# Layer 0 of a two-layer attention kernel: probabilities turned in fp32, split into high and low parts on the way out of PSUM; theta keys convolved as two column strips

## The edit

The fp32 probabilities are turned as they are, into two PSUM banks used in turn. ScalarE rounds the turned tile to bf16 on the way out (`p_t`), and VectorE then subtracts that rounded part from the same PSUM tile to get the low part (`p_t_low`). GpSimd no longer makes `probs_low`. VectorE sums the value parts straight from PSUM, GpSimd multiplies by the inverse of the softmax sum, and VectorE copies the second branch's part on its own. ScalarE copies the turned tile ahead of `rgb_relu`, not behind it. The theta convolution writes its two halves to two halves of the partitions of one bank, each from 64 weight columns, where before it had 128 (the 64 twice) and two banks.

```diff
-            def conv_th(h, t, bank):
-                pe.matmul(bank[:, 0:HALF], w_th[:, :], x_rows[:, t % XR, h * HF:(h + 1) * HF, :],
-                          start=True, stop=True).then_inc(th_done, 1)
+            def conv_th(t):
+                for h in range(2):
+                    mm = pe.matmul(mc_ps[h * CI:(h + 1) * CI, 0:HALF], w_th[:, h * CI:(h + 1) * CI],
+                                   x_rows[:, t % XR, h * HF:(h + 1) * HF, :], start=True, stop=True,
+                                   skip_group_check=True)
+                mm.then_inc(th_done, 1)
...
             def turn_tile(n):
...
                 pe.wait_ge(exp_done, n + 1)
-                if n > 0:
-                    pe.wait_ge(t_act, n)
-                for k in range(BLOCKS):
-                    mm = pe.transpose(th_ps[0:KB, k * P:(k + 1) * P], high(probs[:, par, :])[:, k * FAR:k * FAR + KB],
-                                      ident16[:, :])
-                mm.then_inc(high_turned, 1)
-                pe.wait_ge(low_ready, n + 1)
-                if n > 0:
-                    pe.wait_ge(t_dve, n)
-                for k in range(BLOCKS):
-                    mm = pe.transpose(tl_ps[0:KB, k * P:(k + 1) * P], probs_low[:, par, k * FAR:k * FAR + KB],
-                                      ident16f[:, :])
-                mm.then_inc(low_turned, 1)
+                if n >= 2:
+                    pe.wait_ge(t_dve, n - 1)
+                for k in range(BLOCKS):
+                    mm = pe.transpose(t_ps[0:KB, n % 2, k * P:(k + 1) * P], probs[:, n % RP, k * FAR:k * FAR + KB],
+                                      ident[:, :])
+                mm.then_inc(turned, 1)
...
             def value_tile(n):
...
-                pe.wait_ge(t_act, n + 1)
                 pe.wait_ge(t_dve, n + 1)
                 pe.wait_ge(f_ready, n + 1)
                 if n > 0:
-                    pe.wait_ge(y_divided, n)
+                    pe.wait_ge(y_summed, n)
+                    pe.wait_ge(rgb_taken, n)
...
         @block.scalar
...
             def take_t(n):
-                act.wait_ge(high_turned, n + 1)
-                act.copy(p_t[:, n % 2, :, :], th_ps[0:KB, 0:BLOCKS * P].rearrange("p (k q) -> p k q", q=P)
+                act.wait_ge(turned, n + 1)
+                act.copy(p_t[:, n % 2, :, :], t_ps[0:KB, n % 2, :].rearrange("p (k q) -> p k q", q=P)
                          ).then_inc(t_act, 1)
...
                     exp(ct, n)
-                    rgb_relu(r, ct, n)
                     if n >= 2:
                         take_t(n - 2)
+                    rgb_relu(r, ct, n)
...
         @block.vector
...
             def take_t(n):
-                dve.wait_ge(low_turned, n + 1)
-                dve.tensor_copy(p_t_low[:, n % 2, :, :], tl_ps[0:KB, 0:BLOCKS * P].rearrange("p (k q) -> p k q", q=P)
-                                ).then_inc(t_dve, 1)
-
-            def divide(n):
-
-                ct = n % TILES
+                dve.wait_ge(t_act, n + 1)
+                dve.tensor_tensor(p_t_low[:, n % 2, :, :], t_ps[0:KB, n % 2, :].rearrange("p (k q) -> p k q", q=P),
+                                  p_t[:, n % 2, :, :], ALU.subtract).then_inc(t_dve, 1)
+
+            def sum_y(n):
+
                 dve.wait_ge(exp_done, n + 1)
-                dve.reciprocal(factor[:, ct, 0:GP], sums[:, ct:ct + 1].broadcast_to([P, GP])).then_inc(inverted, 1)
-                dve.wait_ge(inverted, n + 1)
+                if n >= 2:
+                    dve.wait_ge(y_ready, n - 1)
+                dve.reciprocal(inverse[:, n % 2:n % 2 + 1], sums[:, n % TILES:n % TILES + 1]).then_inc(inverted, 1)
                 dve.wait_ge(pv_done, n + 1)
-                dve.tensor_tensor(y_sb[:, ct, 0:GP + 1, :], y_ps[:, 0:(GP + 1) * CI].rearrange("p (a k) -> p a k", k=CI),
-                                  factor[:, ct, :].rearrange("p (a o) -> p a o", o=1).broadcast_to([P, GP + 1, CI]),
-                                  ALU.mult).then_inc(y_divided, 1)
-                dve.wait_ge(y_divided, n + 1)
-                dve.tensor_reduce(y_sb[:, ct, GP + 1, :], y_sb[:, ct, 0:GP, :].rearrange("p a k -> p k a"),
-                                  AX.X, ALU.add).then_inc(y_ready, 1)
+                dve.tensor_reduce(y_sum[:, n % 2, :], y_ps[:, 0:GP * CI].rearrange("p (a k) -> p k a", k=CI),
+                                  AX.X, ALU.add).then_inc(y_summed, 1)
+                dve.tensor_copy(y_sb[:, n % TILES, 0, :], y_ps[:, GP * CI:(GP + 1) * CI]).then_inc(rgb_taken, 1)
...
                     mask_scores(ct, r, n)
                     if n >= 3:
-                        divide(n - 3)
+                        sum_y(n - 3)
                     if n >= 2:
                         take_t(n - 2)
...
         @block.gpsimd
...
-            def low_parts(ct, n):
-
-                pool.wait_ge(exp_done, n + 1)
-                pool.tensor_tensor(probs_low[:, ct % RP, :], probs[:, ct % RP, :], high(probs[:, ct % RP, :]),
-                                   ALU.subtract).then_inc(low_ready, 1)
+            def scale_y(n):
+
+                r, ct = divmod(n, TILES)
+                pool.wait_ge(inverted, n + 1)
+                pool.wait_ge(y_summed, n + 1)
+                if r > 0:
+                    pool.wait_ge(yt_done, r * 2 - 1 + ct // 3)
+                pool.tensor_tensor(y_sb[:, ct, 1, :], y_sum[:, n % 2, :],
+                                   inverse[:, n % 2:n % 2 + 1].broadcast_to([P, CI]), ALU.mult).then_inc(y_ready, 1)
```

More of the change, by code:

```diff
@@ L215, in layer0 @@
         probs = sb("probs0", [P, RP, NKEYS])
-        probs_low = sb("probs_low0", [P, RP, NKEYS], F16)
         sums = sb("sums", [P, TILES])
-        factor = sb("factor", [P, TILES, GP + 1])
+        inverse = sb("inverse", [P, 2])
+        y_sum = sb("y_sum", [P, 2, CI])
         f_relu = sb("f_relu", [RK, 2, P])
@@ L222, in layer0 @@
         p_t_low = sb("p_t_low", [KB, 2, BLOCKS, P], F16)
-        ident16 = sb("ident16", [P, P], BF16)
-        ident16f = sb("ident16f", [P, P], F16)
-        y_sb = sb("y_sb0", [P, TILES, GP + 2, CI])
+        y_sb = sb("y_sb0", [P, TILES, 2, CI])
         y_t = sb("y_t0", [P, 3 * P])
@@ L229, in layer0 @@
         s_ps = ctx.enter_context(nc.psum_tensor("s_ps", [P, 2, 512], F32))
-        th_ps = ctx.enter_context(nc.psum_tensor("t_high_ps", [P, 1024], BF16))
-        tl_ps = ctx.enter_context(nc.psum_tensor("t_low_ps", [P, 1024], F16))
+        t_ps = ctx.enter_context(nc.psum_tensor("t_ps", [P, 2, 512], F32))
         y_ps = ctx.enter_context(nc.psum_tensor("y_ps", [P, 512], F32))
@@ L259, in layer0 @@
         q_ready = sem("q_ready")
-        ident_cast = sem("ident_cast")
         s_done = sem("s_done")
@@ L263, in layer0 @@
         max_lifted = sem("max_lifted")
-        low_ready = sem("low_ready")
         exp_done = sem("exp_done0")
@@ L267, in layer0 @@
         f_ready = sem("f_ready")
-        high_turned = sem("high_turned")
-        low_turned = sem("low_turned")
+        turned = sem("turned")
         t_act = sem("t_act")
@@ L273, in layer0 @@
         inverted = sem("inverted0")
-        y_divided = sem("y_divided")
+        y_summed = sem("y_summed")
+        rgb_taken = sem("rgb_taken")
         y_ready = sem("y_ready0")
@@ L401, in _ @@
             pe.wait_ge(w_ready, 8)
-            pe.wait_ge(ident_cast, 2)
-            def conv_th(h, t, bank):
-                pe.matmul(bank[:, 0:HALF], w_th[:, :], x_rows[:, t % XR, h * HF:(h + 1) * HF, :],
-                          start=True, stop=True).then_inc(th_done, 1)
+            def conv_th(t):
[4 more added lines that the diff above has]
+                mm.then_inc(th_done, 1)
             def conv_g(t):
@@ L415, in start_g @@
             def start_g(r):
-                pe.wait_ge(b_ready, r * 2 + 2)
-                pe.wait_ge(q_ready, r * 2 + 2)
+                pe.wait_ge(b_ready, r * 2 + 1)
+                pe.wait_ge(q_ready, r * 2 + 1)
                 pe.wait_ge(x_loaded[(r + LEAD) % XR], times(r + LEAD, XR))
@@ L432, in _ @@
                 if t > 0:
-                    pe.wait_ge(th_ready, 2 * t - 1)
-                conv_th(0, t, mc_ps)
-                if t > 0:
                     pe.wait_ge(th_ready, 2 * t)
-                conv_th(1, t, ma_ps)
-            pe.wait_ge(th_ready, 2 * LEAD - 1)
-            conv_ph(0, 0, mc_ps)
+                conv_th(t)
             pe.wait_ge(g_summed, LEAD)
-            conv_ph(1, 0, mb_ps)
+            conv_ph(0, 0, mb_ps)
+            pe.wait_ge(th_ready, 2 * LEAD)
+            conv_ph(1, 0, mc_ps)
             start_g(0)
@@ L488, in turn_y @@
                     mm = pe.transpose(ma_ps[:, n * P:(n + 1) * P],
-                                      y_sb[:, 3 * h + n, GP:GP + 2, :].rearrange("p a k -> p (a k)"), ident[:, :])
+                                      y_sb[:, 3 * h + n, :, :].rearrange("p a k -> p (a k)"), ident[:, :])
                 mm.then_inc(yt_done, 1)
@@ L504, in job_y @@
                     pe.wait_ge(y_ready, r * TILES - 3)
```

(73 more changed lines are left out.)

## The program it belongs to

```python
g  = neighborhoods(conv1x1(x, g_w, g_b))          # values, 17 taps x 8 frames
th = neighborhoods(conv1x1(x, theta_w, theta_b))  # keys
ph = conv1x1(x, phi_w, phi_b)                     # queries
f  = einsum('pfc,pck->pfk', ph, th)
attn = softmax(f, axis=-1)
y  = einsum('pfk,pkc->pfc', attn, g)
f_r = relu(a[:, None, :] + b[:, :, None]) / T
y_r = einsum('pft,pti->pfi', f_r, g_r)
return conv1x1(y, W_w, W_b) + conv1x1(y_r, rgb_W_w, rgb_W_b) + x
```

## The kernel as it stood

| what | value |
|---|---|
| median time | 5165.66 us |
| the profiled execution: its time, its span | 5170.42 us, 5168.6 us |
| mean granted TensorE clock (1 is full speed) | 0.987 |
| stretch 600 to 1500 us (inside layer 0): tiles | 289, so 3.11 us each |
| the same stretch, PE busy | 875.09 of 900 us (97%) |
| the same stretch, DVE busy | 774.40 us (86%), 2.68 us a tile |
| the same stretch, ACT busy | 623.53 us, POOL busy 423.02 us |
| the same stretch, granted clock | 1.00 |
| the same stretch, DVE work done once or twice per image row (z_row 87.2, g_parts 33.0, g_sum 32.5, th 29.4 and 28.8, q_all 29.2 and 28.8) | 268.9 us |
| the same stretch, ACT's wait ahead of the exponential for VectorE's `lifted` | 254.4 us, 203 times |
| the same stretch, DVE's wait for scores | 68.4 us, 153 times |

### One profiled run, no edit

The page is one execution under the profiler, slowest core; times in us unless marked ns, Lnnn a source line. Parts: engine busy times, 40 slices in busy tenths (PEclk is TensorE's granted clock), DMA queues, the critical chain, the costliest instruction groups (busy, mean ns, idle before and its releaser), DMA issues.

```text
span 5168.6 us, 192271 instructions
## 1 busy us (share of the span) xinstructions
PE 4951.7 (96%) x81042; PEld 3331.6 (64%) x81760; DVE 4028.7 (78%) x8157; ACT 3273.4 (63%) x6635; POOL 3514.4 (68%) x3850
## 2 busy tenths in 40 slices
PE   5999999999999978999999999999999999999999
PEld 4777777777777745666666666666666666666665
DVE  3888888888888877777777777777777778777775
ACT  1666666667666745666666666666666666666666
POOL 1444444444444435888888888888888888888888
PEclk8999999999999989999999999999999999999999
DMA  8666666666666631001001001001001000100000
GB/s 156 131 132 134 133 133 135 133 132 135 135 134 134 134 83 43 14 14 49 14 14 51 14 12 51 14 14 51 14 12 50 14 14 15 48 14 14 14 14 16
DMA packets 619263, 331.94 MB, mean 64 GB/s; under 512 B 583867, under 2 KB 585321, under 8 KB 614121
## 3 DMA queue, kind: packets, MB, share of 16 engines
q1 hardware_dynamic: 618409, 319.60, 26.4%
HBM read 211.25 MB, written 108.28 MB: 62 GB/s over the span
## 4 chain that ended last, share of the span: by engine, by line
PE 53%; DVE 6%; issue 4%; POOL 0%; ACT 0%; DVEq 0%; POOLq 0%; ACTq 0%
PE o_ps L1146 18%; PE st_ps L1133 13%; PE mx_ps L1104 7%; PE st_ps L1131 7%; DVE part_max L1390 4%; PE mx_ps L1112 2%; PE m_ps L1092 2%; PE m_ps L1127 1%; PE m_ps L1160 1%; PE m_ps L1154 1%; PE m_ps L1161 1%; POOL probs_low L1075 0%; DVE v_f L1431 0%; PE mx_ps L1118 0%; DVE v_max L1436 0%
## 5 line engine op out<-in xcount | busy, mean ns | idle before, releaser
L1075 POOL TENSOR_TENSOR probs_low<-probs 128x512 f16<-128x512 f32 x2592 | 2652.6, 1046 | 608.9 <-ACT probs L1293 595.0
L1293 ACT ACTIVATE probs<-st_ps 128x512 f32<-128x512 f32 x2592 | 1498.0, 596 | 994.5 <-PE st_ps L1133 983.0
L1390 DVE TENSOR_REDUCE part_max<-mx_ps 128x2 f32<-128x1024 f32 (+1 forms) x1440 | 1542.5, 1114 | 281.6 <-PE mx_ps L1104 269.9
L1146 PEld LDWEIGHTS o_ps<-v_t,probs 128*128 128x128 bf16 x20736 | 1104.3, 98 | 674.8 <-issue 438.6
L1133 PE MATMUL st_ps<-q_hl,k_hi 128*128 128x512 f32 x2592 | 1498.8, 584 | 3.4 <-DVE q_mx L1401 3.4
L1146 PE MATMUL o_ps<-v_t,probs 128*128 128x65 f16 (+1 forms) x20736 | 1384.4, 196 | 1.9 <-POOL probs_low L1075 1.8
L834 POOL TENSOR_TENSOR probs_low<-probs 128x336 f16<-128x336 f32 x576 | 430.4, 747 | 914.3 <-ACT probs L666 914.2
L1146 PE MATMUL o_ps<-v_t,probs_low 128*128 128x65 f16 x10368 | 1049.8, 193 | 0.0
L1146 PEld LDWEIGHTS o_ps<-v_t,probs_low 128*128 128x128 f16 x10368 | 817.4, 99 | 0.0
L1131 PE MATMUL st_ps<-q_mx,k_lo 128*128 128x512 bf16 x1874 | 715.4, 382 | 0.2 <-ACT probs L1293 0.2
L666 ACT ACTIVATE probs<-neg_s,lifted 128x336 f32<-128x336 f32 x576 | 331.4, 575 | 515.2 <-DVE lifted L755 504.1
(11 more groups left out here) (160 smaller groups left out, 7763.0 us busy)
## 6 DMA issues: line engine op xcount, KB each, us to landing
g_far<-layer_g SPq DMA_DIRECT2D x96, 720.0 KB, 5.6
g_near<-layer_g SPq DMA_DIRECT2D x96, 432.0 KB, 4.9
x_rows<-in_x_dram SPq DMA_DIRECT2D x96, 384.0 KB, 3.8
layer_out<-z_row SPq DMA_DIRECT2D x96, 384.0 KB, 4.7
x_sb<-layer_out SPq DMA_DIRECT2D x32, 1152.0 KB, 9.3
out_dram<-res SPq DMA_DIRECT2D x144, 256.0 KB, 2.0
layer_g<-g_parts SPq DMA_DIRECT2D x96, 288.0 KB, 3.4
gr_win<-rgb_fields_padded SPq DMA_DIRECT2D x480, 33.5 KB
```

What stands on the lines that cost most here:

```text
L1075: pool.tensor_tensor(probs_low[:, kt % RING_P, :], probs[:, kt % RING_P, :], prob_high(kt), ALU.subtract).then_inc(low_done, 1)
L1146: mm = pe.matmul(out, part[:, q * P:(q + 1) * P], some, start=(kt == 0 and q == 0 and n == 0), stop=(kt == KT - 1 and n == 2), skip_group_ ...
L1293: act.activation(probs[:, kt % RING_P, :], st_ps[:, kt % 2, :], ACT.Exp).then_inc(exp_done, 1)
L1390: dve.tensor_reduce(part_max[:, :].rearrange("p (half q s) -> p half q s", half=2, s=SUBS)[:, :, tile, sub], mx_ps[:, use % MX:use % MX + ...
```

## Measured

Change in run time: +3.6%.

The changed kernel takes 5354.14 us (median of 4 runs, 5350.63 to 5354.95) against 5166.57 us for the kernel before (median of 4): a ratio of 1.0362, 95% interval [1.0345, 1.0378], so 3.6% slower. The profiled execution's span grew from 5168.6 to 5348.6 us, by 180 us. All of that is layer 0: between 600 and 1500 us the trace now has 262.5 tiles (262 masks, 263 subtractions) where it had 289, so a tile takes 900 / 262.5 = 3.43 us instead of 3.11, and 576 x 0.32 = 184 us. From layer 0's first mask to its last the two traces show 1783.6 and 1964.1 us, 180.5 us more.

The account below looks back on a forecast made before the run. The prediction took TensorE as the bound before and VectorE's in-order chain after: 2.55 plus about 0.85 makes 3.4 us a tile against 3.11. 576 x 0.3 adds about 170 us: 5335 us, 8 times in 10 between 5230 and 5420.

Parts of the forecast that it names:

- VectorE's in-order wait: Layer 0: VectorE's `take_t` of tile n-2 waits for ScalarE's rounding, behind tile n's exponential, which needs `lifted`; 3.4 us a tile.
- From the mask's start to where VectorE goes on behind the subtraction: Layer 0, VectorE: mask to `lifted` 0.70 us, exponential 0.58, rounding 0.57, hand-overs 0.1, subtraction about 0.6; 2.55 us.
- the row's other work: Layer 0, VectorE's remaining work of a row: 0.93 us a tile, about 0.85 with overlap.
- The work that VectorE has while ScalarE is busy: During ScalarE's exponential and rounding, 1.25 us, VectorE has only the reciprocal, the sum and a copy: about 0.75 us.
- The subtraction of 512 fp32 values out of PSUM: VectorE's new subtraction: 0.68 us, priced by `g_sum`, against 0.41 for the old copy; with overlap about 0.6.
- The tile with the most back-to-back VectorE work: Layer 0, the one tile showing back-to-back VectorE work: from 3.03 us, mask to mask, to about 3.55.
- Turning was to stay level: TensorE's turning of the probabilities in layer 0: its time stays about level.
- the ring: Layer 0 loop: VectorE's `lifted`, ScalarE's exponential and rounding, VectorE's subtraction, then its next mask; forecast as VectorE's in-order chain, 3.4 us.
- TensorE is the bound now: Layer 0 of the kernel before: TensorE, busy for 97% of a 3.11 us tile, sets the pace.
- 75 us of TensorE gain: Layer 0, theta halves run together: about 0.8 us a row, 0.13 a tile, about 75 us less by TensorE alone.
- the stated way to the other side: VectorE's chain fits under 3.0 us, hand-overs hidden behind row work; TensorE's saving shows, about 5090 us; chance of faster 0.11.
- Waits of TensorE, named as a risk: TensorE's waits on the low part could add to the forecast time; no size given.

## Looking back

### Why the prediction was right on the time, and wrong on TensorE

**The main cause, VectorE's in-order wait, was named and priced rightly.** The change makes VectorE's subtraction of tile n-2 wait for ScalarE's rounding, which stands behind the exponential of tile n, which needs VectorE's mask of tile n. The trace of the changed kernel shows that wait in all of its tiles, 0.77 us on the mean, and a tile went from 3.11 to 3.43 us, where 3.4 was forecast; 5354 us where 5335 was forecast. VectorE's work per tile fell from 2.68 to 2.61 us, and its idle time grew from 0.43 to 0.82 us. Three runs show that this wait is the cause. With ScalarE's order swapped, so that the rounding comes ahead of the exponential, the kernel took 5209 us. With the same subtraction done on a constant, so that VectorE no longer waits for the rounding, it took 5170 us (that kernel leaves out the low part; its instructions are as long). With the relu put back ahead of the rounding, which lengthens the wait by 0.29 us, it took 5510 us in a single run. The kernel before took 5159 us beside these three.

**The pieces held, with small misses that nearly cancel.** From the mask's start to where VectorE goes on behind the subtraction the prediction summed 2.55 us; the tile shown has 1002.52 - 1000.02 = 2.50 (2.58 to the subtraction's own end). For the row's other work it had 0.85 us a tile; what is left of the mean tile is 3.43 - 2.50 = 0.93, some hand-overs included. The work that VectorE has while ScalarE is busy was put at 0.75 us and takes 1001.17 - 1000.70 = 0.47, which only makes the wait longer and not the tile. The subtraction of 512 fp32 values out of PSUM was priced at 0.68 by another instruction of that shape, and took 0.686. The tile with the most back-to-back VectorE work was to grow from 3.03 to 3.55 us, and grew to 3.62. Turning was to stay level, and did: from its start to the next matmul it takes 0.48 to 0.58 us, where the two turnings took 0.49.

**The dearer subtraction costs only inside the ring.** The run with the constant kept it and lost 0.2%; VectorE's sum and copy out of PSUM, 0.34 and 0.21 us, make up for it against the old multiplication and sum, 0.42 and 0.37. In the changed kernel its extra 0.28 us lies on the ring, and an estimate without it is 3.43 - 0.28 = 3.15 us a tile. The wait with a cheap subtraction was not run, so how the 0.32 us divide between the two stays open.

**The step that failed: "TensorE is the bound now", and with it 75 us of TensorE gain.** The prediction read TensorE's 97% busy share as the bound of all tiles, and said that the theta strips would take 75 us off by TensorE alone. The strips do run side by side: both halves of a row now take 0.80 us, where one took 0.74 and the other 0.80. But they keep the matmul ahead of them longer (0.80 us to the strips, where it was 0.70), and put alone into the kernel before, they gave 1.0018 of its time, no gain. The kernel before has no single bound: VectorE waited for scores in 153 of 290 tiles only, and the half convolution that vanished stood in a tile where VectorE was back to back for 3.03 us before and after; TensorE waited there for ScalarE's copy instead, 22.3 us between 600 and 1500 us. The miss did not reach the forecast time, since the sum went by VectorE's chain; it made the stated way to the other side, 5090 us, too fast as far as the runs show: with VectorE's wait for the rounding gone the kernel came back to 5170 us and not below the kernel before, though in that run TensorE waited 48.3 us of 900 for the rounding.

The Trainium skill, "Perfetto Trace Analysis", section "Identifying the Most-Contended Engine", warns that matmul busy share is not a good measure of how close TensorE is to its roofline, and points to the share of weight loads as one of two better ones. The trace agrees: beside PE's 875.09 us of 900, its weight loads were busy for 650.71 us, 72% (a union of intervals), and matmul work taken away bought nothing.

**Waits of TensorE, named as a risk, did not add.** TensorE waits 116.8 / 262 = 0.45 us a tile for the low part, but this is the slack that it has in a tile of 3.43 us: neither VectorE nor ScalarE waits for scores or for a turned tile there.

**Part of the agreement is chance.** In the kernel before the rows of six tiles differ in time: nearly half of the 48 in the stretch take 18.1 us, as from mask to mask 1026.83 - 1008.73 = 18.10, others up to 21.6, and the mean tile of 3.11 us makes 6 x 3.11 = 18.7. The difference is made by stops of TensorE for which the profile names no cause, some 20 us in the stretch: all 20 rows above 18.5 us hold one, and none of the 28 shorter rows does. In the changed kernel all rows take 20.6 to 20.8 us, as 1020.61 - 1000.02 = 20.59. So the change costs a quiet row 2.5 us, 0.41 us a tile, and the mean tile only 0.32, because the long rows are gone. Whether VectorE's wait covers TensorE's stops or they no longer occur is not shown. The prediction added up a quiet tile, 3.4, and set it against the mean of 3.11 without having looked for the stops. Had they stayed, the estimate from these rows is 0.09 us a tile or some 50 us more: about 5405 us, still inside its range.

### What to carry to other kernels

When work that two engines did side by side becomes a relay, the price is where the relay's first runner stands in its engine's order: here the rounding stood behind an exponential that needed the waiting engine's own last result, and moving it ahead on ScalarE took back 2.6 of 3.6%. Add up the loop (what each engine does in order, from a wait to the same wait of the next tile) before adding up busy time; all engines can be under their old busy share while the loop sets the pace. And before counting a saving on the busiest engine, find the tile in which it is saved and look at who ends that tile.

### What the runs showed of the hardware that was not expected

TensorE stops now and then without a wait that the profile can name. The waits of the kernel before, PE, 600 to 1500 us:

```profile
PE y_ps L477 <- issue: 8.5, 9, 1.5
PE y_ps L481 <- issue: 4.0, 3, 2.0
PE t_high_ps L547 <- issue: 2.6, 3, 1.3
PE t_low_ps L554 <- issue: 2.6, 2, 1.7
PE s_ps L461 <- issue: 1.9, 4, 0.8
```

These five lines add up to 19.6 us, single stops of up to 2.0 us, most of that time inside the stream of short matmuls for the values. In the changed kernel the same list holds a single such stop of 0.3 us besides the waits for the low part. What makes them was not tried.

GpSimd's multiplication of 64 values takes 0.29 or 0.30 us in 218 of the changed kernel's 262 tiles between 600 and 1500 us, and 1.20 us in the other 44. The timeline of the changed kernel, POOL:

```profile
1002.67 1.20 POOL L825 TENSOR_TENSOR y_sb<-y_sum,inverse 128x64 f32<-128x64 f32 x1
...
1006.29 0.29 POOL L825 TENSOR_TENSOR y_sb<-y_sum,inverse 128x64 f32<-128x64 f32 x1
```

The long one ends at 1003.87, just after VectorE's `g_parts` (1003.04 to 1003.71), an instruction whose two inputs both lie in SBUF; the short one ran beside an operation that reads PSUM. All 44 long ones stand beside a `g_parts` and end 0.15 to 0.16 us after it, and no short one does. In the runs with the rounding moved, with the constant and with the relu moved back, no multiplication meets a `g_parts`, and all 813 of that stretch take 0.28 to 0.30 us. GpSimd's spans are rough, and no run was made to test the link, but it has no exception here.

Both halves of the theta convolution share TensorE almost without loss: four records take 0.80 us. The Trainium skill, "TensorEngine Tiling (Array Packing)", section "Key Properties", says that different tiles of the array work independently and can load weights and multiply in parallel; the trace agrees, by these 0.80 us. What was not expected is that the full-width matmul ahead of them holds TensorE longer. In the changed kernel the output's matmul takes 1018.74 - 1018.00 = 0.74 us until the strips start, and 0.65 us, in every row, where the full-width convolution of the queries follows it.
